# Weight sums moved from GpSimd to VectorE, the gathers of the second pass and the residual loads moved in GpSimd's queue, and prologues reordered, in a four-layer kernel

## The chip, the cores and the metric

The kernel runs on one core of a Trainium2 chip, as one program. Times are device microseconds. Before the change the median of three runs is 1718.79 us (1716.4 to 1720.3). The engines are TensorE (PE), VectorE (DVE), ScalarE (ACT), GpSimd (POOL) and SyncE (SP). Each takes its own instructions in order, and semaphores tie them together.

## The reference

The input x is 32 batches of 64 x 1024 floats. Four layers are added to it in turn:

```
x = x + einsum('bct,bcd->bdt', x, W0[condition])          # L0: a 64x64 matrix per batch
x = x + mlp(x)                                            # L1, below
x = x + s4d(x)                                            # L2: convolution over t, one kernel per channel
x = x + einsum('bct,bcd->bdt', x, W3[subject]) + bias     # L3
mlp:  lora_add(base, inp, A, B) = base + 0.5 * B[id] @ (A[id] @ inp)      (rank 16, id per batch)
      gate = lora_add(x @ W_gate.T, x, ...);  up = lora_add(x @ W_up.T, x, ...)   (1024 -> 2752)
      act  = silu(gate) * up
      out  = lora_add(act @ W_down.T, act, ...)                                    (2752 -> 1024)
s4d:  K from 64 complex modes per channel; y = causal_conv(x, K) + D * x, masked by length
```

All of it is in float32. The MLP is most of the arithmetic: its tokens are the 32 x 64 rows of x.

## The kernel before

**Precision and tiling.** P = 128. The 2048 tokens of the MLP are cut into four chunks of 512 (8 batches each), and two chunks c = 0, 1 make a pass p; there are two passes. Every float32 operand of a matmul is split in two halves: ACT writes the high half, rounded (line 855), DVE subtracts it from the raw value to get the low half, and PE makes three matmuls of each product (`split3`, line 1168). The products of two chunks with two blocks of weights are made in the manner of Strassen, seven products for eight: Q1, Q6, Q5, Q7, Q2, Q3, Q4. DVE makes the sums of weights that this needs, `asum`, from four raw blocks A11, A21, A12, A22 that SP loads.

**The course of a pass.** First a prologue: L0 (`l0`, one pair of batches each), the 64 odd columns of gate and up (`rest_main`, `rest_lora`, `rest_silu`, `rest_out`), and the four LoRA units `unit(p, 0..3)`, x times the A matrices, whose masked results are `t_hl`. Units 0 and 1 are chunk 0, units 2 and 3 chunk 1. Then 21 frames. A frame makes 128 columns of gate and up for both chunks: seven products of 12 matmuls, and small matmuls that add LoRA B (`lora_b`, with `lb_hl`) and gather LoRA A of the down projection (`a_down`). ACT and DVE split the operands of the next frame and evacuate this one. DVE's order in a frame is: lb split, first sum u2, four `asum` sums, t5, splits of Q6 and Q5, u3, splits of Q7 and Q2, g1, split of Q3, and the last sums and products (`frame`, line 1854). After the frames comes the down projection of 78 steps (`DOWN`), in eight segments that alternate between two groups of four PSUM banks (`BANKS`): a product step multiplies 128 columns of act, an adapt step adds LoRA B of the down projection. After pass 1 come the kernel of the S4D layer, its convolution as 64 Toeplitz products, and L3.

**The weight sums.** The down projection needs sums of four blocks of its weights too. Its first 20 sets are prepared during the frames of pass 0: SP loads a set of 128 x 1024 to `wsum`, POOL makes four sums of 128 x 256 and stores them to `ws_dram` (`store_sums`), from which both passes' down steps load them.

**POOL's queue.** POOL also issues, in the order of its code: `wbd` of the first pass (weights of L0), the sixteen gathers of LoRA A of the down projection, one for each batch of the pass (`gather_ad`, line 684), the rows of LoRA B for each frame (`load_lb`, four indirect gathers behind one row step), `wbd1` for L0 of the second pass, the loads of the residual x for the down projection (`residual_in`, to `x0r`), the gathers for the adapt steps (`load_adapt`, to `draw`), and the stores of results. `load_lb(0, f)` waits only until DVE has split the rows of frame f - 1:

```
if f > 0:
    mine = row_b[:, 4 * p:4 * p + 4]
    pool.wait_ge(lb_lo, n_f(p, f, 1))
    pool.tensor_scalar(mine, mine, 1.0, None, ALU.add).then_inc(row_next, 1)
    pool.wait_ge(row_next, p * (NF - 1) + f)
```

The loads of the residual wait for `d_lo`, the count of down steps whose low half DVE has made. SP's loads of down weights and activations have a ring of four raw buffers (`RAW_RING`).

## Time and profile before

| what | value |
|---|---|
| median of three runs | 1718.79 us |
| the profiled execution | 1718.79 us, span 1717.1 us |
| granted PE clock, mean | 0.986 |
| PE busy | 1656.9 us (96%) |
| PE weight load busy | 1420.6 us (83%) |
| DVE busy | 1266.4 us (74%) |
| ACT busy | 709.3 us (41%) |
| POOL busy | 460.5 us (27%) |
| chain that ended last | PE 73%, DVE 11%, DMA 6%, issue 4%, POOL 2%, ACT 2% |

One core's execution was recorded. The span runs from its first to its last instruction, and what lies around it is 1.7 us. "Busy" is the time in which an engine had an instruction of its own under way. The chain is followed back from the last instruction, at each step to what released it. A row of a timeline is a start in us, a duration, the engine, the line of the program, the operation, output and inputs, a count where several stood in a row, and in square brackets the idle time ahead of it with what ended it.

The places in the program by the profile: frames of pass 0 from 99.48 to 542.56, its down projection from 564.98, prologue of pass 1 from 792.60, frames from 828.20 to 1289.2, down projection to 1526, then the convolution and L3.

### The profile page before, as it was taken

The page shows a single profiled execution, that of the slowest core. Times are in us where ns is not written, and L with a number is a line of the kernel's source. Part 1 is how long each engine was busy: PE and PEld are TensorE (multiplying, and loading weights), DVE is VectorE, ACT ScalarE, POOL GpSimd, SP SyncE. Part 2 cuts the span into 40 slices and gives each one's busy share as a digit, 9 for nine tenths or more (in the row PEclk, how much of TensorE's full clock was granted, in tenths as well). Part 3 has the DMA queues.
Part 4 walks back from the last instruction along what each step waited for, and adds up shares of the span by engine and source line. Part 5 has one row for each costly group of instructions (what it writes and reads, how often), then busy time and mean ns, then how long its engine had stood idle before and what let it go on. Part 6 is the DMA issues. An engine that isn't in the chain of part 4 may idle for free.

```text
span 1717.1 us, 27107 instructions
## 1 busy us (share of the span) xinstructions
PE 1656.9 (96%) x8664; PEld 1420.6 (83%) x8664; DVE 1266.4 (74%) x1801; ACT 709.3 (41%) x1075; POOL 460.5 (27%) x525
## 2 busy tenths in 40 slices
PE   6899999999998998999999999999999999989998
PEld 6778888888887877888888888888887787879997
DVE  4877778777874875765777777777758987658887
ACT  4433333333332543433333333333334633346656
POOL 6135654444442010002121222222211100443330
PEclk9999999999999999999999999999999999999999
DMA  8545655554556687775333333333327877667744
GB/s 242 192 149 162 187 177 158 167 158 161 161 162 239 224 280 269 243 268 174 111 119 106 117 119 104 113 119 107 116 94 234 270 245 242 230 244 244 239 167 196
DMA packets 148090, 313.73 MB, mean 183 GB/s; under 512 B 18243, under 2 KB 42979, under 8 KB 146755
## 3 DMA queue, kind: packets, MB, share of 16 engines
q1 hardware_dynamic: 110578, 218.17, 39.2%
q0 software_dynamic: 20176, 63.43, 11.6%
q10 hardware_dynamic: 17280, 31.46, 4.9%
q8 instruction: 27, 0.44, 0.1%
q14 instruction: 29, 0.23, 0.0%
HBM read 249.78 MB, written 69.50 MB: 186 GB/s over the span
## 4 chain that ended last, share of the span: by engine, by line
PE 73%; DVE 11%; DMA 6%; issue 4%; POOL 2%; ACT 2%; SPq 1%; another core or an unknown queue 1%; ACTq 0%; DVEq 0%; POOLq 0%
PE ps L1168 55%; PE ps L1437 5%; PE ps L1206 4%; PE ps L1434 3%; DVE dhl L1915 3%; DMA ysub<-act_dram 2%; DMA draw<-in_bd,row_d 1%; PE ps L1466 1%; POOL wbd L658 1%; PE ps L1247 1%; PE ps L1245 1%; DVE draw L1927 1%; DVE xop L1819 1%; PE ps L1450 1%; ACT dhl L855 1%
## 5 line engine op out<-in xcount | busy, mean ns | idle before, releaser
L1168 PE MATMUL ps<-xop,aop_a 128*128 128x512 f32 x2016 | 474.4, 391 | 0.8 <-DVE aop_a L1842 0.8
L1168 PEld LDWEIGHTS ps<-xop,aop_a 128*128 128x128 f32 x2016 | 373.9, 188 | 75.3 <-issue 1.0
L1168 PE MATMUL ps<-dhl 128*128 128x512 f32 x1680 | 390.4, 393 | 8.5 <-DVE dhl L1915 8.4
L1168 PEld LDWEIGHTS ps<-dhl 128*128 128x128 f32 x1680 | 315.8, 189 | 80.2 <-DVE dhl L1915 14.9
L1168 PE MATMUL ps<-xop,aop_b 128*128 128x512 f32 x1512 | 368.7, 393 | 4.9 <-issue 3.1
L1168 PEld LDWEIGHTS ps<-xop,aop_b 128*128 128x128 f32 x1512 | 280.6, 190 | 60.4 <-issue 5.3
L855 ACT ACTIVATE dhl<-draw 128x1024 fp32r<-128x1024 f32 x156 | 164.6, 1059 | 264.8 <-PE ps L1168 155.1
L1915 DVE TENSOR_TENSOR dhl<-draw,dhl 128x1024 fp32r<-128x1024 f32 x156 | 189.8, 1221 | 78.2 <-ACT dhl L855 76.1
L658 POOL DMA_INDIRECT lb_raw<-in_bgu,row_b x168 | 176.9, 1053 | 76.5 <-issue 38.7
L672 POOL TENSOR_SCALAR row_b<-row_b 128x4 int32<-128x4 int32 x40 | 22.6, 566 | 529.4 <-DVE lb_hl L1859 529.4
L1842 DVE TENSOR_TENSOR aop_b<-raw,aop_b 128x512 fp32r<-128x512 f32 x84 | 61.4, 731 | 81.1 <-ACT aop_b L855 80.9
L855 ACT ACTIVATE aop_a<-asum 128x512 fp32r<-128x512 f32 x84 | 48.6, 625 | 171.0 <-DVE asum L1834 137.4
L1206 PEld LDWEIGHTS ps<-t_hl,lb_hl 128*128 128x128 f32 x672 | 97.6, 190 | 9.9
L1437 PE MATMUL ps<-ug,toep 128*128 128x192 f32 (+5 forms) x768 | 104.0, 286 | 0.0
L1437 PEld LDWEIGHTS ps<-ug,toep 128*128 128x128 f32 x768 | 103.7, 196 | 0.0
L1206 PE MATMUL ps<-t_hl,lb_hl 128*128 128x256 f32 x672 | 100.4, 282 | 0.0
L1884 DVE TENSOR_TENSOR g<-ps,u 128x512 f32<-128x512 f32 x42 | 29.0, 691 | 59.4 <-PE ps L1206 59.4
L1842 DVE TENSOR_TENSOR aop_a<-asum,aop_a 128x512 fp32r<-128x512 f32 x84 | 68.4, 852 | 2.7 <-ACT aop_a L855 2.7
L855 ACT ACTIVATE aop_a<-raw 128x512 fp32r<-128x512 f32 x84 | 52.6, 626 | 42.6 <-PE ps L1168 24.8
L843 POOL COPY ug<-x1s 128x256 f32 x64 | 42.1, 661 | 102.2 <-PE ps L1437 94.9
L968 ACT ACTIVATE g<-ps 128x512 f32<-128x512 f32 x42 | 25.1, 597 | 103.0 <-PE ps L1206 103.0
L1168 PE MATMUL ps<-xop,whl 128*128 128x256 f32 (+1 forms) x360 | 59.6, 326 | 7.6 <-DVE whl L1726 6.1
(240 smaller groups left out, 2307.9 us busy)
## 6 DMA issues: line engine op xcount, KB each, us to landing
raw<-in_wgu SPq DMA_DIRECT2D x168, 256.0 KB
draw<-act_dram SPq DMA_DIRECT2D x140, 256.0 KB
rtoep<-k_dram SPq DMA_DIRECT2D x64, 512.0 KB, 4.4
draw<-ws_dram SPq DMA_DIRECT2D x80, 256.0 KB
draw<-in_wd SPq DMA_DIRECT2D x76, 256.0 KB
ysub<-act_dram SPq DMA_DIRECT2D x60, 256.0 KB
wsum<-in_wds SPq DMA_DIRECT2D x20, 512.0 KB
act_dram<-t ACTq DMA_DIRECT2D x40, 256.0 KB, 2.1
```

The lines of the kernel that those rows point to most:

```text
L658: pool.indirect_dma_start(out=dst, out_offset=None, in_=table, in_offset=bass.IndirectOffsetOnAxis(ap=index, axis=0)).then_inc(landed, 16)
L672: pool.tensor_scalar(mine, mine, 1.0, None, ALU.add).then_inc(row_next, 1)
L843: pool.tensor_copy(ug[:, j, :, :].rearrange("p l (c b) -> p l c b", c=NCH), x1h[:, :, :, :, g * URING + j]).then_inc(ug_ready, 1)
L855: return act.activation(dst, src, ACT.Copy)
L968: act.activation(g0[:, :], ps[:, BA, :], ACT.Silu).then_inc(silu_done, 1)
L1168: ins = pe.matmul(bank, wt, r, start=start and k == 0 and n == 0, stop=stop and k == nk - 1 and n == 2, skip_group_check=True)
L1206: ins = pe.matmul(bank[:, half * HT:half * HT + HT], tile[:, hl, 4 * c + 2 * half + g, :], t_hl[:, c, g, half, :], start=False, stop=stop ...
L1434: pe.matmul(y[:, d * B:], tile[:, j, block], u_hl[:, j, part, 0:n], start=d == 0 and m == 0, stop=False)
L1437: ins = pe.matmul(y[:, d * B:], toep[:, j, block], u[:, 0:n], start=False, stop=d == KB - 1)
L1842: tt(aop(i, 1), a_source(i), f32(aop(i, 0)), ALU.subtract).then_inc(a_lo, 1)
L1884: tt(g1[:, :], ps[:, BC, :], u2[:, :], ALU.add).then_inc(ev, 1)
L1915: tt(hl[:, 1, :, :], draw[s % RAW_RING][:, :, :], f32(hl[:, 0, :, :]), ALU.subtract).then_inc(d_lo, 1)
```

## The change

1. The four weight sums of a set go from POOL to DVE, into `frame`, between the split of Q2 and g1. POOL only stores them. A set is summed in frame v + 1. ACT's wait for the last store is dropped.
2. The sixteen LoRA A gathers of the second pass, which stood in groups of four behind the stores in frames 4 to 7, now stand in one block ahead of `load_lb(0, 1)`.
3. `wbd1` is gathered behind the last store of sums, and not ahead of the last set of sums.
4. The loads of the residual are gated on four steps in a row (24 to 27 in pass 0 for 24, 26, 28, 30), and in pass 1 on steps 6 to 9 for 21, 23, 25, 27.
5. In the prologues the splits of unit 3 stand behind the first rest output, and other operations change places. Units 2 and 3 use the banks of units 0 and 1, with a wait for DVE's mask product (`t_step`), and the bank groups and their waits are others.

```diff
@@ constants @@
-BANKS = ((6, 7, 2, 3), (0, 1, 4, 5))
+BANKS = ((6, 7, 0, 1), (2, 3, 4, 5))
-        UNIT_BANK = ((6, 7, 2, 3), (0, 4, 6, 7))
-        REST_BANK = ((0, 5), (1, 5))
+        TGB = (6, 3)
+        REST_BANK = ((0, 5), (2, 5))
@@ GpSimd, start of the program and frames of pass 0 @@
             load_lb(0, 0)
             pool.wait_ge(ad_gathered, 16 * 2 * CB)
+            gather_ads(1)
             pool.dma_start(len_i[:, :], length.partition_broadcast(P)).then_inc(par_in, 16)
-
-            def store_sums(v):
-
-                a11, a21, a12, a22, s1 = (wsum[:, i, :] for i in range(5))
-                pool.wait_ge(ws_in, 16 * (v + 1))
-                pool.tensor_tensor(s1, a21, a22, ALU.add).then_inc(ws_sum, 1)
...
-                pool.wait_ge(ws_sum, 4 * (v + 1))
-                pool.dma_start(ws_dram[v], wsum[:, 1:5, :]).then_inc(ws_stored, 16)
-
             for f in range(1, NF):
                 load_lb(0, f)
-                if f > 1:
-                    store_sums(f - 2)
-                if 4 <= f < 8:
-
-                    gather_ads(1, *divmod(f - 4, 2))
+
+                pool.wait_ge(ws_sum, 4 * f)
+                pool.dma_start(ws_dram[f - 1], wsum[:, 1:5, :]).then_inc(ws_stored, 16)
             pool.wait_ge(prod, n_f(0, NF - 1, PER_F) + 1)
             for n in range(NQ):
                 rows_of(wbd1[:, n, :], w0[:, :], row_w[:, NQ + n:NQ + n + 1], w0_in[NQ])
-            store_sums(NF - 2)
@@ GpSimd, residual_in @@
-                        pool.wait_ge(d_lo, n_lo(p, at + 2 * i))
+                        pool.wait_ge(d_lo, n_lo(p, at + i))
...
-            residual_in(1, 21)
+            residual_in(1, 6)
@@ ScalarE, pass_ @@
+                lr_split(p)
                 for kh in range(2):
                     unit_hi(p, 2, kh)
-                lr_split(p)
+                if first:
+                    form_hi(0, 4)
+                rest_silu(p, 0)
                 for kh in range(2):
                     unit_hi(p, 3, kh)
-                rest_silu(p, 0)
-                if first:
-                    form_hi(0, 4)
                 act.wait_ge(w_used, p * USED_PASS + 8)
                 a_split(p, 0, Q1)
                 a_split(p, 0, Q6)
+                if first:
+                    form_hi(0, 5)
+                xraw_free(act, p)
+                ad_split(p, -1, None)
                 act.wait_ge(w_used, p * USED_PASS + 9)
                 a_split(p, 0, Q5)
                 a_split(p, 0, Q7)
-                if first:
-                    form_hi(0, 5)
                 rest_silu(p, 1)
-                xraw_free(act, p)
-                ad_split(p, -1, None)
...
                 if first:
-
-                    act.wait_ge(ws_stored, 16 * LEFT)
                     for q in range(NQ):
                         l0_copy(1, q)
@@ TensorE @@
             def unit(p, u):
+                if u >= 2:
+                    pe.wait_ge(t_step, p * T_STEPS + 3 * (u - 2) + 1)
-                bank = ps[:, UNIT_BANK[p][u], 0:HT]
+                bank = ps[:, TGB[p] + half, 0:HT]
...
                     if p == 0:
-                        pe.wait_ge(l0_copied, NQ + (5, 5, 6, 6)[j])
+                        pe.wait_ge(l0_copied, NQ + (5, 5, 7, 7)[j])
                     elif j >= 2:
-                        pe.wait_ge(ev, n_ev(p, NF) - 3)
+                        pe.wait_ge(ev, n_ev(p, NF) - 1)
...
                 pe.wait_ge(x_lo, p * NPROD + 4)
-                if p:
-                    pe.wait_ge(d_ev, n_evd(0, 9, 0))
                 unit(p, 2)
@@ VectorE, frame @@
+            def weight_sums(v):
+
+                a11, a21, a12, a22, s1 = (wsum[:, i, :] for i in range(5))
+                dve.wait_ge(ws_in, 16 * (v + 1))
+                tt(s1, a21, a22, ALU.add).then_inc(ws_sum, 1)
+                dve.wait_ge(ws_sum, 4 * v + 1)
+                tt(a22, s1, a11, ALU.subtract).then_inc(ws_sum, 1)
+                tt(a21, a11, a21, ALU.subtract).then_inc(ws_sum, 1)
+                dve.wait_ge(ws_sum, 4 * v + 2)
+                tt(a12, a12, a22, ALU.subtract).then_inc(ws_sum, 1)
...
                 if not last:
                     a_low(p, f + 1, Q7)
                     a_low(p, f + 1, Q2)
+                if p == 0 and not (isinstance(f, int) and f == 0):
+                    weight_sums(f - 1)
                 dve.wait_ge(prod, n + 6)
                 tt(g1[:, :], ps[:, BC, :], u2[:, :], ALU.add).then_inc(ev, 1)
@@ VectorE, pass_ @@
+                t_unit(p, 0)
+                lr_lo_part(p)
                 for kh in range(2):
                     unit_lo(p, 2, kh)
-                t_unit(p, 0)
                 t_unit(p, 1)
-                lr_lo_part(p)
+                if first:
+                    t4_raw(p)
+                    form_lo(p, 4)
+                rest_out(p, 0)
                 for kh in range(2):
                     unit_lo(p, 3, kh)
...
                 t_unit(p, 2)
-                t_unit(p, 3)
                 sums(p, 0)
                 a_low(p, 0, Q1)
                 a_low(p, 0, Q6)
-                a_low(p, 0, Q5)
-                a_low(p, 0, Q7)
+                t_unit(p, 3)
                 if first:
                     t3_raw(p)
                     form_lo(p, 5)
+                ad_low(p, -1, None)
+                a_low(p, 0, Q5)
+                a_low(p, 0, Q7)
                 rest_out(p, 1)
-                ad_low(p, -1, None)
```

The change puts instructions in another order on POOL and DVE. In the rows below DMA is a transfer that the engine issues, and the brackets hold the semaphores that an instruction waits for. POOL before, from the rows of frame 0 on, is given first; `lb_raw<-in_bgu` are the gathers of LoRA B, the TENSOR_SCALAR on `row_b` is the row step.

```order
L658 DMA lb_raw<-in_bgu,row_b 128x256 [waits x0_stored,x_lo,x_sum]
L658 DMA lb_raw<-in_bgu,row_b 128x256 x3
L716 DMA len_i<-in_length 128x32 [waits ad_gathered]
L672 TENSOR_SCALAR row_b<-row_b 128x4 [waits lb_lo]
L658 DMA lb_raw<-in_bgu,row_b 128x256 [waits row_next]
L658 DMA lb_raw<-in_bgu,row_b 128x256 x3
```

After the change there stand between the first four gathers and the row step four such loops (one is shown), each run four times, with the DMA of `ad_of_batches` in it.

```order
L658 DMA lb_raw<-in_bgu,row_b 128x256 [waits x0_stored,x_lo,x_sum]
L658 DMA lb_raw<-in_bgu,row_b 128x256 x3
L707 UNCONDITIONAL_BRANCH [waits ad_gathered]
L707 ISA
L679 TENSOR_LOAD ids
L679 ISA x2
L684 ISA
L684 DMA ad_of_batches<-in_ad 128x8x48
L707 REGISTER_ALU
L707 COMPARE_AND_BRANCH
```

So sixteen transfers that stood further down now stand ahead of the rows of frame 1. The next place is POOL at the end of the frames of pass 0. Before, from the last rows of LoRA B on:

```order
L658 DMA wbd_68<-in_w,row_w 128x128 [waits products_done]
L658 DMA wbd_68<-in_w,row_w 128x128 x7
L722 TENSOR_TENSOR wsum<-wsum 128x256 [waits ws_in]
L724 TENSOR_TENSOR wsum<-wsum 128x256 [waits ws_sum]
L725 TENSOR_TENSOR wsum<-wsum 128x256
L727 TENSOR_TENSOR wsum<-wsum 128x256 [waits ws_sum]
L729 DMA ws_dram<-wsum 128x1024 [waits ws_sum]
```

After the change:

```order
L658 DMA lb_raw<-in_bgu,row_b 128x256 [waits row_next]
L658 DMA lb_raw<-in_bgu,row_b 128x256 x3
L722 DMA ws_dram<-wsum 128x1024 [waits ws_sum]
L658 DMA wbd_68<-in_w,row_w 128x128 [waits products_done]
L658 DMA wbd_68<-in_w,row_w 128x128 x7
```

The eight gathers of `wbd1` and the last store have changed places. The third place is DVE in the prologue of pass 1; before, from the LoRA rest split (`lr_hl`) to the mask product of unit 2 (`t_87`), where `whl` is a split of a unit and `u_83`, `act_rest` are the rest output:

```order
L1730 TENSOR_TENSOR lr_hl<-lr_raw,lr_hl 128x1024 [waits lr_hi]
L1725 TENSOR_TENSOR whl<-wraw,whl 128x4x4x16 [waits w_hi]
L1726 TENSOR_TENSOR whl<-wraw,whl 128x4x4x16
L1725 TENSOR_TENSOR whl<-wraw,whl 128x4x4x16 [waits w_hi]
L1726 TENSOR_TENSOR whl<-wraw,whl 128x4x4x16
L1777 TENSOR_TENSOR u_83<-g_84,ps 64x512 [waits silu_done]
L1779 CAST act_rest<-u_83 64x512 [waits rest_mul]
L1781 TENSOR_TENSOR act_rest<-u_83,act_rest 64x512 [waits rest_step]
L1741 TENSOR_TENSOR t_87<-ps,mask_51 128x256 [waits w_used]
```

After, from the mask product of unit 1 on:

```order
L1723 TENSOR_TENSOR t_87<-ps,mask_51 128x256 [waits w_used]
L1729 CAST t_hl<-t_87 64x256 [waits t_step]
L1729 CAST t_hl<-t_87 64x256
L1733 TENSOR_TENSOR t_hl<-t_87,t_hl 64x256 [waits t_step] x2
L1759 TENSOR_TENSOR u_83<-g_84,ps 64x512 [waits silu_done]
L1761 CAST act_rest<-u_83 64x512 [waits rest_mul]
L1763 TENSOR_TENSOR act_rest<-u_83,act_rest 64x512 [waits rest_step]
L1707 TENSOR_TENSOR whl<-wraw,whl 128x4x4x16 [waits w_hi]
L1708 TENSOR_TENSOR whl<-wraw,whl 128x4x4x16
L1707 TENSOR_TENSOR whl<-wraw,whl 128x4x4x16 [waits w_hi]
L1708 TENSOR_TENSOR whl<-wraw,whl 128x4x4x16
L1723 TENSOR_TENSOR t_87<-ps,mask_51 128x256 [waits w_used]
```

The split of unit 3 stood ahead of the rest output and stands behind it; ACT's order is changed in the same way.

## Rows read from the trace of the kernel before

**Rows 1.** Windows by stage: wall, then busy us (instructions) of each engine, clock, DMA

```profile
core 0: us, PE busy (x) PEld busy (x) DVE busy (x) ACT busy (x) POOL busy (x), PEclk, DMA share, GB/s
...
99.50:520.60 421.10, 419.32 (x2055) 354.81 (x2054) 330.50 (x457) 157.93 (x266) 196.95 (x206) 1.00 0.52 164
...
828.20:1289.20 461.00, 461.00 (x2267) 390.29 (x2266) 328.48 (x498) 174.27 (x293) 92.78 (x100) 1.00 0.35 113
```

**Rows 2.** Timeline of PE, frames 6 and 7: start, us, engine, line, what, [idle]

```profile
226.33 4.41 PE L1168 MATMUL ps<-xop,aop_b 128*128 128x512 f32 x12 [1.78 <-DVE t L1871]
...
234.94 8.35 PE L1168 MATMUL ps<-xop,aop_a 128*128 128x512 f32 x36
```

**Rows 3.** Timelines of DVE, ACT and PE in steady frames of both passes

```profile
300.86 8.35 PE L1168 MATMUL ps<-xop,aop_a 128*128 128x512 f32 x36
...
304.77 1.05 ACT L855 ACTIVATE lb_hl<-lb_raw 128x1024 fp32r<-128x1024 f32 x1
...
309.31 0.69 DVE L1831 TENSOR_TENSOR asum<-raw 128x512 f32<-128x512 f32 x1 [1.03 <-DMA raw<-in_wgu]
...
312.45 2.31 DVE L1842 TENSOR_TENSOR aop_a<-asum,aop_a 128x512 fp32r<-128x512 f32 x2
...
316.61 0.63 ACT L855 ACTIVATE aop_b<-raw 128x512 fp32r<-128x512 f32 x1
...
970.75 1.34 DVE L1842 TENSOR_TENSOR aop_a<-asum,aop_a 128x512 fp32r<-128x512 f32 x2
```

**Rows 4.** Timeline of POOL at the start: the gathers

```profile
19.27 5.45 POOL L684 DMA_DIRECT2D ad_of_batches<-in_ad  x6
...
45.69 0.88 POOL L684 DMA_DIRECT2D ad_of_batches<-in_ad  x1 [5.19 <-issue]
...
78.19 0.95 POOL L658 DMA_INDIRECT lb_raw<-in_bgu,row_b  x1 [0.31 <-issue]
...
89.33 1.10 POOL L658 DMA_INDIRECT lb_raw<-in_bgu,row_b  x1 [0.30 <-issue]
```

**Rows 5.** Timelines of ACT, DVE and PE in frames 0 and 1

```profile
81.05 1.06 ACT L855 ACTIVATE lb_hl<-lb_raw 128x1024 fp32r<-128x1024 f32 x1 [1.34 <-DMA lb_raw<-in_bgu,row_b]
...
109.82 0.68 DVE L1871 TENSOR_TENSOR t<-ps,u 128x512 f32<-128x512 f32 x1
...
114.53 2.91 PE L1168 MATMUL ps<-xop,aop_b 128*128 128x512 f32 x12
```

**Rows 6.** Timelines of POOL and DVE at the handover of pass 0

```profile
523.77 1.07 POOL L658 DMA_INDIRECT wbd<-in_w,row_w  x1 [7.43 <-PE ps L1168]
...
533.22 0.94 POOL L658 DMA_INDIRECT wbd<-in_w,row_w  x1 [0.30 <-issue]
...
545.05 2.44 DVE L1915 TENSOR_TENSOR dhl<-draw,dhl 128x1024 fp32r<-128x1024 f32 x2 [4.16 <-ACT dhl L855]
...
547.41 0.68 DVE L1895 TENSOR_TENSOR t<-ps,t 128x512 f32<-128x512 f32 x1
```

**Rows 7.** Timelines of PE and DVE in the prologue of pass 1

```profile
807.89 6.05 PE L1168 MATMUL ps<-xop,whl 128*128 128x256 f32 x36 [3.27 <-DVE whl L1726]
...
814.74 12.67 PE L1168 MATMUL ps<-xop,whl 128*128 128x256 f32 x72
...
816.76 0.69 DVE L1781 TENSOR_TENSOR act_rest<-u,act_rest 64x512 fp32r<-64x512 f32 x1
```

**Rows 8.** Timelines of ACT and PE at the first adapt step of pass 0

```profile
658.00 2.95 ACT L855 ACTIVATE dhl<-draw 128x1024 fp32r<-128x1024 f32 x3 [10.83 <-DMA draw<-in_bd,row_d]
...
660.37 3.78 PE L1354 MATMUL ps<-t_hl,dhl 128*128 128x256 f32 x16 [5.55 <-DVE dhl L1915]
```

**Rows 9.** DMA queues in 1320:1340, 1340:1360, 1360:1380: packets, MB, share of 16 engines

```profile
q1 hardware_dynamic: 3757, 5.48, 85.9%
...
q1 hardware_dynamic: 1848, 3.36, 50.4%
...
q0 software_dynamic: 886, 3.15, 46.1%
```

24 lines of the change are left out of this document (7 added, 17 removed).

## The prediction

> **What bounds the kernel now.** The table of windows comes first [rows 1]: in the 21 frames of pass 0 the matmul engine (PE) is busy 419.3 of 421.1 us, in those of pass 1 461.0 of 461.0, at full granted clock. A frame is one fixed row of matmuls, 21.97 us from start to start. So inside frames nothing that VectorE (DVE), ScalarE (ACT), GpSimd (POOL) or SyncE (SP) does costs anything until it makes PE wait. Second, PE's timeline, for the gaps: a whole frame pair shows one, in frame 6 of pass 0, which starts at 209.34: idle 1.78 us, and the next twelve matmuls take 4.41 us where a group of twelve takes 2.75 [rows 2]. The next frame begins at 234.94, 3.6 us late. This is the pattern I use below: a stall of about 2 us or more costs itself and some 1.6 us of slower matmuls. All other room lies at the seams: the two prologues, the handover from frames to the down projection, and the down steps. Third, therefore, the timelines of the other engines at the seams, to see what releases PE there.
>
> **The weight sums.** POOL's four sums per frame go, DVE gets four of 128x256. DVE does a 128x512 sum in 0.69 us [rows 3], so I estimate 0.4 each and 1.6 us a frame. They stand between the split of Q2 and the g1 sum. In the frame that starts at 300.86, ACT's split for Q2 is done at 317.24 [rows 3] and DVE's 0.7 later, so the sums run from about 17.0 to 18.6 us of the frame, and the g1 sum, which started at 18.4, is late by 0.2 us. PE next waits for DVE several us later: 0 us, in 20 frames; if the cover were gone, 0.2 a frame. The two splits of DVE beside POOL's sums are no longer slowed. That pair takes 2.31 us in pass 0 and 1.34 in pass 1 [rows 3]; this buys slack, not time, PE being full. The Trainium skill, SBUF — State Buffer, "SBUF: two separate sides", says that a VectorE operation with two SBUF inputs and a GpSimd operation that reads SBUF exclude each other for a whole instruction. By that rule alone the change would win time wherever DVE sets the end; by the rows it sets none inside frames.
>
> **POOL's queue.** This is where the change bites. POOL now issues, behind the gathers of lb(0) (last one ends 79.14 [rows 4]), all sixteen gathers of the second pass, and only then lb(1). The first sixteen took from 19.27 to 46.57, 27.3 us; the first six went at 0.91 each [rows 4]. Bounds for the block: 14.6 us (all at 0.91) and 32 us (2.0 each). I take 28, the row of the same sixteen. Then lb(1): four gathers at 1.4 [rows 4] and 0.8 for the row step, 6.4: issued by about 114.5; lb(0) reached ACT 1.9 us after its last issue (81.05 [rows 5] against 79.14), so lb(1) lands near 116.5 (102 to 121). In the old order it had long landed when ACT came to it, 3.9 us into a frame, at about 103.4. ACT and DVE are in order: behind the late lb split stand ACT's copy of p1, DVE's u2, the four asum sums and t5. From the landing that is 1.05 + 1.22 + 0.6 + 0.6 + 2.5 + 0.7 = 6.7 us. PE needs t5 for the product Q3 of frame 1, which began at 114.53; t5 was ready at 110.5 [rows 5]. It is now ready near 123.2: 9 us lost (0 to 14). Frame 0 loses some 2 us too, since the raw blocks for frame 1 now share the DMA engines with the gathers, and my prologue reckoning below is late by 1 to 3 there; lb(1) is not made later by it, so this lies inside the 9.
>
> In steady frames lb(f+1) now stands behind the store of sums f-1, which waits for DVE: sums done at 18.6, store 0.6, row step and gathers 6.4, landing 1.9: 27.5, or 5.5 us into the next frame, where ACT takes lb at 3.9 (304.77 less 300.86) [rows 3]. The chain above then gives t5 at 12.2; PE wants it at 15.0, and asum waits until 8.45 for raw block A22 anyway [rows 3]. Slack: lb may land up to 8.3. So 0, and 1 us a frame for each us beyond.
>
> What goes: the gathers between stores in frames 3 to 6, which held back the store of frame 5 and led to the stall in frame 6: -3.6 us [rows 2].
>
> **Handover of pass 0.** The eight wbd gathers ended at 534.16 and the last sums were made behind them. Now the store of sums 19 stands first. It waits for DVE, which makes them behind u3 at about 533.3 to 535.0; store to 535.7, eight gathers at 1.32 (523.77 to 534.16) to 546.2, landing 548.2. DVE then adds the identity (1.2), does the two splits (2.4) that before were done by 547.4, and t5 comes at 551.9 in place of 547.41 [rows 6]. PE's second transposed product waits for that t5: +4.5 us (3 to 6.5). ACT's wait for the last store is dropped, and gives 0: it was over long before ACT got there, behind act_hl at 552.
>
> **Prologues.** The split of unit 3 now stands behind rest_out on both engines. In pass 1 PE went from the rest LoRA product straight on at 814.74 [rows 7]. Now: silu until 815.5, rest_out's three operations until 817.45 (the last begins at 816.76 [rows 7]), first half of the split 0.75: 818.2, +3.5 us, and with slower matmuls as after 807.89 (6.05 us for 36 matmuls that take 4.55 at full speed [rows 7]) up to 5. I take 4.2. Units 2 and 3 reuse the banks of 0 and 1 and wait for DVE's first mask product: it runs 4 us ahead. In pass 0 the same order costs PE some 6 us by 68.9, but the end of frame 0 hangs on raw blocks and DVE, as said.
>
> **Down steps.** The residual loads of pass 0 are now gated on steps 24 to 27, not 24, 26, 28, 30, so the first adapt gather leaves POOL some 9 us earlier. It landed at 658.0, and PE stood 5.55 us and then ran 3.78 for the 2.08 of other adapt steps [rows 8]. But the 16 DMA engines had little room: the eight loads (4.2 MB) take 12.3 us of all engines, by 3.15 MB in 46.1% of 20 us [rows 9], the gather is at their end in the same queue, and they start at step 24 as before. Bounds: 0, and 7.3 (all gone); I take -2.5. In pass 1 they move from step 21 to steps 6 to 9, ahead of the ten steps with three loads each, in which SP's queue alone fills 85.9% [rows 9]. Free there: 14% of 27.5 us, 3.9; in steps 6 to 9 about 4 more (SP alone 50.4% where a step has two loads [rows 9]). Missing: 12.3 - 7.9 = 4.4. Bounds 0 (the ring of four hides it) and 8.4; I take +4.5. The Trainium skill, DMA: Bandwidth & Descriptors, "Queues, rings and completion order", has each DMA engine take turns between its queues packet by packet; the two even shares of 1360 to 1380 agree with it. By that rule SP has half for 24.6 us where it needs 18.3, and is 6 us short; the sum would be 1.5 higher.
>
> **Banks.** At the start of the down steps of pass 1 the third bank is freed by the last add and not by t5: four operations of 0.69 later, less the 1.4 us of matmuls into the first two banks, partly where PE waits anyway: +0.6 (0 to 1.5). The other bank swaps move waits of the same length.
>
> **Sum.** 9 - 3.6 + 4.5 + 4.2 - 2.5 + 4.5 + 0.6 = +16.7 us. The profiled execution took 1718.79 us (span 1717.1), which is also the median of the three runs. So 1735.5.
>
> **Rivals.** R1, lb falls out of its slack in every frame of pass 0: for it, wsum, three raw blocks, the act stores and now lb all land within 7 us around the frame's start, some 2.6 MB; against it, 2.8 us of slack. If lb lands at 9.3, each of 19 frames gains 1 us: 1754. R2, the burst of pass 1 is hidden by the four-deep ring and the first prologue costs nothing: 4.5 less, 1731. For it: PE has no gap in those steps now; against it, DVE was full there and had nothing in hand. R3, on the other side: POOL's queue is faster than its first pass showed. If the sixteen gathers go at the 0.91 of the first six, lb(1) lands near 103 and is in time: from a landing of about 107 on nothing is lost but the 2 us of frame 0. With it the adapt gather is in time too: 16.7 - 7 - 4.8 = +4.9, and with the burst of pass 1 hidden +0.4: 1719, not slower. Against it: of the 26 gathers issued while DVE was busy all had 0.7 us or more before them. R4, the sixteen gathers hit a full ring, as the last of the first pass did (5.19 us [rows 4]), later than I count: 5 more, 1741.
>
> **Chances.** Forecast 0.52, R1 0.12, R2 0.17, R3 0.05, R4 0.12, other 0.02. The range reaches from below R2 to above R4 and part of the way to R1: 1726 to 1749. Below 0.2%, 3.4 us, this kernel's runs can't tell a change. Only R3 and a chance pile of lower bounds end there: faster 0.03, same 0.05, slower 0.92.
>
> **What would show it.** In the new profile: POOL's sixteen gathers in one block from 79, lb split on ACT in frame 1 near 116, PE idle twice in frame 1 with 9 us in all; no gap in frame 6; frame starts 21.97 apart from frame 2 on; wbd landing near 548; a gap before unit 3 in both prologues; a shorter wait at the first adapt step; new gaps at steps 10 to 20 of pass 1. Wrong if frame 1 starts Q3 before 118, if frames are longer than 22 us, or if the ysub loads of pass 1 arrive on time.

## The result and the profile after

The changed kernel took 1781.3 us, median of four runs (1780.0 to 1784.6), against 1718.3 before: a ratio of 1.0369, 95% interval 1.0351 to 1.0389. The forecast was 1735.5, range 1726 to 1749. The direction was right and the size was not: 63 us in place of 16.7. Its profiled execution took 1782.2 us.

From the page of the profile after: the span, the busy time of each engine, and the shares of the chain that ended last.

```profile
span 1780.7 us, 27132 instructions
...
PE 1667.6 (94%) x8664; PEld 1422.4 (80%) x8664; DVE 1256.3 (71%) x1881; ACT 706.8 (40%) x1075; POOL 379.8 (21%) x445
...
PE 49%; DVE 7%; DMA 5%; issue 2%; POOL 2%; ACT 1%; SPq 1%; another core or an unknown queue 0%; DVEq 0%; ACTq 0%
```

POOL is busy 81 us less. DVE, which got eighty operations more, is busy 10 us less than before, and yet everything is later. The windows of the changed kernel, cut where PE starts frame 1, frame 20, the down steps, the prologue of pass 1, frame 20 of pass 1 and the convolution, answer to [rows 1]; columns are as there.

```profile
0.00:106.12 106.12, 78.16 (x428) 70.65 (x429) 66.91 (x109) 41.36 (x58) 47.91 (x64) 0.89 0.72 217
106.12:571.31 465.19, 427.55 (x2055) 353.25 (x2054) 319.45 (x532) 155.26 (x265) 101.54 (x117) 1.00 0.44 142
571.31:622.91 51.60, 41.50 (x246) 37.77 (x245) 23.56 (x36) 15.18 (x19) 11.69 (x13) 0.87 0.57 201
622.91:844.01 221.10, 217.88 (x987) 180.01 (x986) 155.36 (x137) 96.39 (x88) 27.50 (x34) 1.00 0.80 267
844.01:1323.46 479.45, 472.57 (x2355) 402.06 (x2353) 339.36 (x532) 176.78 (x305) 97.04 (x102) 0.99 0.34 112
1323.46:1591.00 267.54, 249.54 (x1231) 203.84 (x1229) 200.81 (x237) 102.62 (x105) 50.20 (x56) 0.99 0.69 231
1591.00:1780.70 189.70, 180.41 (x1376) 174.81 (x1376) 150.81 (x302) 119.19 (x237) 43.95 (x62) 0.97 0.60 210
```

The same cuts in the kernel before, and my terms beside them. Two of the rows of before are the handover and the down steps of pass 1:

```profile
520.59:564.98 44.39, 39.08 (x247) 35.26 (x245) 22.19 (x31) 14.56 (x18) 11.72 (x13) 0.96 0.60 216
...
1267.21:1528.69 261.48, 250.53 (x1230) 205.06 (x1228) 200.73 (x237) 102.45 (x105) 49.47 (x56) 0.99 0.72 236
```

| stretch | before | after | moved | forecast |
|---|---|---|---|---|
| start to frame 1 | 99.48 | 106.12 | +6.6 | +2 |
| frames 1 to 19 of pass 0 | 421.11 | 465.19 | +44.1 | 7 - 3.6 = +3.4 |
| frame 20, handover | 44.39 | 51.60 | +7.2 | +4.5 |
| down steps of pass 0 | 227.62 | 221.10 | -6.5 | -2.5 |
| prologue and frames 0 to 19 of pass 1 | 474.61 | 479.45 | +4.8 | +4.2 |
| frame 20 and down steps of pass 1 | 261.48 | 267.54 | +6.1 | +5.1 |
| convolution and L3 | 188.41 | 189.70 | +1.3 | 0 |

The moves add up to 63.6 us, the difference of the spans. Without the second line they are 19.5, and the forecast without it is 13.3. So one line carries most of the error: PE is still at full granted clock there, and stands idle 37.6 of 465 us.

**A frame after the change.** PE's frames start at 277.37 and 301.70, 24.3 apart. Timelines of PE, DVE, POOL, SP and ACT over that piece (start, us, engine, line, what, idle ahead of it), in the order in which the work goes round:

```profile
294.68 3.00 PE L1150 MATMUL ps<-xop,aop_b 128*128 128x512 f32 x12 [1.61 <-DVE t L1864]
...
293.87 0.68 DVE L1864 TENSOR_TENSOR t<-ps,u 128x512 f32<-128x512 f32 x1
294.47 1.28 DVE L1824 TENSOR_TENSOR aop_a<-asum,aop_a 128x512 fp32r<-128x512 f32 x2
...
298.94 0.42 DVE L1845 TENSOR_TENSOR wsum<-wsum 128x256 f32<-128x256 f32 x1
...
299.65 0.59 POOL L722 DMA_DIRECT2D ws_dram<-wsum  x1 [17.83 <-DVE wsum L1845]
...
302.74 0.33 SPq L490 DMA_DIRECT2D wsum<-in_wds  x1
303.61 4.28 SPq L464 DMA_DIRECT2D raw<-in_wgu  x4
...
300.91 1.05 POOL L658 DMA_INDIRECT lb_raw<-in_bgu,row_b  x1 [0.28 <-POOL row_b L672]
...
304.77 1.38 POOL L658 DMA_INDIRECT lb_raw<-in_bgu,row_b  x1 [0.30 <-issue]
...
312.21 1.06 ACT L839 ACTIVATE lb_hl<-lb_raw 128x1024 fp32r<-128x1024 f32 x1 [5.53 <-DMA lb_raw<-in_bgu,row_b]
...
318.18 0.68 DVE L1864 TENSOR_TENSOR t<-ps,u 128x512 f32<-128x512 f32 x1
318.99 3.01 PE L1150 MATMUL ps<-xop,aop_b 128*128 128x512 f32 x12 [1.61 <-DVE t L1864]
```

From t5 (293.87) to the next t5 (318.18) it is 24.31 us, and PE follows: before Q3 it waits for t5. The way round has four legs: end of t5 to the last sum 4.8 us (the splits of DVE that stand between, u3, and the sums); last sum to the last of the four gathers 6.8; from there to ACT's start, which is the landing, 6.3 on average (5.8 to 6.6 in the steady frames); ACT's split and DVE's operations to the end of t5 6.65. The sum is 24.55, and 19 frames in 465.19 us are 24.48 each. Nothing in the loop is PE's. ACT stands 5.5 us for the landing, POOL 17.8 for the sums: each engine waits for another, and none is busy throughout.

**What runs beside the landing.** SP reloads `wsum` for the next set only when the store of this one has landed, so the reload at 302.74 shows that the store, issued at 299.65, had landed by then. That is 3.4 us before POOL was through with the last gather at 306.15. In all steady frames the store landed 2.8 to 3.6 us after its issue. From the end of the last gather to the landing of the rows (306.15 to 312.18) the queues of SP (q1), ACT (q10) and POOL (q0) moved, in packets, MB and share of the 16 DMA engines:

```profile
q1 hardware_dynamic: 593, 1.25, 64.7%
q10 hardware_dynamic: 265, 0.50, 21.3%
q0 software_dynamic: 109, 0.27, 12.1%
```

### The profile page after: what moved, and what is told of

Its sections match the earlier page's. It is cut to its first block, busy times and chain, and to the rows that moved or that the text cites. A ratio compares the mean times of both kernels' runs of the same rounds, so it can differ in the third digit from the quotient of the medians.

```text
span 1780.7 us, 27132 instructions
## 1 busy us (share of the span) xinstructions
PE 1667.6 (94%) x8664; PEld 1422.4 (80%) x8664; DVE 1256.3 (71%) x1881; ACT 706.8 (40%) x1075; POOL 379.8 (21%) x445
## 4 chain that ended last, share of the span: by engine, by line
PE 49%; DVE 7%; DMA 5%; issue 2%; POOL 2%; ACT 1%; SPq 1%; another core or an unknown queue 0%; DVEq 0%; ACTq 0%
PE ps L1150 34%; PE ps L1419 5%; DMA ysub<-act_dram 4%; PE ps L1416 3%; DVE dhl L1910 2%; PE ps L1190 2%; POOL wbd L658 2%; PE ps L1448 1%; DMA draw<-in_bd,row_d 1%; DVE draw L1922 1%; PE ps L1432 1%; PE ps L1163 1%; PE ps L1231 1%; PE ps L1229 1%; ACT dhl L839 1%
## 5 line engine op out<-in xcount | busy, mean ns | idle before, releaser
L1852 DVE TENSOR_TENSOR lb_hl<-lb_raw,lb_hl 128x1024 fp32r<-128x1024 f32 x42 | 51.5, 1225 | 124.4 <-ACT lb_hl L839 124.4
L839 ACT ACTIVATE lb_hl<-lb_raw 128x1024 fp32r<-128x1024 f32 x42 | 44.2, 1053 | 113.8 <-DMA lb_raw<-in_bgu,row_b 113.8
L722 POOL DMA_DIRECT2D ws_dram<-wsum x20 | 11.7, 586 | 351.2 <-DVE wsum L1845 351.2
L1150 PE MATMUL ps<-xop,whl 128*128 128x256 f32 (+1 forms) x360 | 65.0, 347 | 17.5 <-DVE whl L1708 16.1
L1150 PEld LDWEIGHTS ps<-xop,whl 128*128 128x128 f32 x360 | 58.3, 218 | 23.7 <-issue 16.3
L1922 DVE TENSOR_TENSOR draw<-draw,ysub 128x512 f32<-128x512 f32 x60 | 41.3, 689 | 41.0 <-DMA ysub<-act_dram 40.8
```

Source lines behind the costliest of these rows:

```text
L839: return act.activation(dst, src, ACT.Copy)
L1150: ins = pe.matmul(bank, wt, r, start=start and k == 0 and n == 0, stop=stop and k == nk - 1 and n == 2, skip_group_check=True)
L1852: tt(lb_hl[:, 1, :, :], lb_raw[:, :, :], f32(lb_hl[:, 0, :, :]), ALU.subtract).then_inc(lb_lo, 1)
L1922: tt(b, b, ysub[n % 2][:, :], ALU.subtract).then_inc(diff_done, 1)
```

## The experiments

Theory L was that this loop sets the frame wherever it is longer than PE's 21.97 us. The main rivals: D, that DVE's own order became too long; T, that DMA traffic makes the rows late whatever the order is.

**a1_store_behind**: the rows of the next frame ahead of the store of the sums.

```diff
+            def store(v):
+                pool.wait_ge(ws_sum, 4 * (v + 1))
+                pool.dma_start(ws_dram[v], wsum[:, 1:5, :]).then_inc(ws_stored, 16)
...
             for f in range(1, NF):
                 load_lb(0, f)
...
-                pool.wait_ge(ws_sum, 4 * f)
-                pool.dma_start(ws_dram[f - 1], wsum[:, 1:5, :]).then_inc(ws_stored, 16)
+                if f > 1:
+                    store(f - 2)
+            store(NF - 2)
```

> The changed kernel, but POOL issues the LoRA B rows of the next frame ahead of the store of this frame's sums, as the kernel before did; the sums stay on DVE. Theory L (a closed loop): in the changed kernel sums, store, row step, gathers, landing (6.1 us), ACT's split, DVE's split and DVE's chain up to t5 and the sums form a loop of 24.3 us, longer than PE's frame of 21.97, and it sets the frame. Here the rows no longer wait for the sums: frames of pass 0 go back to 21.97, 19 x 2.34 = 44 us less than the changed kernel, 1737. Theory D (DVE's own order became too long with 1.6 us more in each frame): frames stay near 24.3 and the time near 1781. Theory T (traffic of DMA delays the landing of the rows whatever the order): frames between 22.5 and 24, time 1750 to 1775.

Measured 1736.4, ratio 1.0091 (1.0059 to 1.0124). Frames 1 to 19 in one window:

```profile
106.18:524.98 418.80, 417.75 (x2055) 353.56 (x2054) 326.23 (x533) 158.40 (x266) 101.91 (x119) 1.00 0.49 159
```

That is 46.4 us less than after the change, with the sums still on DVE. D falls: the frames are at 21.97. T falls as it stood, "whatever the order": here the rows land 1.8 us after the last gather (1.8 to 2.2), as in the kernel before. That traffic lengthens the landing in the changed kernel is another matter, and a3 and a4 bear on it. The frame 6 stall of before [rows 2] is gone too; 1.3 us of frame 1 remain.

**a2_sums_after_u3**: the changed kernel, `weight_sums` moved up by the splits of Q7 and Q2, to just behind u3.

> The changed kernel, with the four sums on DVE moved ahead of the splits of Q7 and Q2 (two operations, 1.2 us, leave the stretch between t5 and the last sum). Theory L: the loop is 24.3 - 1.2 = 23.1 us, the frames follow, 19 x 1.2 = 23 less than the changed kernel: 1758. Theory D: DVE does the same work, no gain: 1781. Theory T: the landing depends on traffic, not on when the rows are issued: a gain under 10.

Measured 1746.3, ratio 1.0150 (1.0133 to 1.0167): 35 less than the changed kernel, where L had said 23. The frames average 22.39 us. From trace to trace the leg of the moved operations fell by 1.2 us, the landing from 6.3 to 5.8 and the leg through POOL from 6.8 to 6.4 (the last gather of a group takes 0.94 in place of 1.38 us). So the loop shrank by 2.1, and 19 x 2.1 is the 40 us by which the frames of the trace are shorter. The direction was L's, but the legs aren't independent of when they run: beside this landing SP's queue moved 0.8 to 1.0 MB, and not 1.1 to 1.3.

**a3_rows_first**: POOL waits for the sums as after the change, but the rows are issued first, the store behind.

```diff
             for f in range(1, NF):
+                if f > 1:
+                    pool.wait_ge(ws_sum, 4 * (f - 1))
                 load_lb(0, f)
...
-                pool.wait_ge(ws_sum, 4 * f)
-                pool.dma_start(ws_dram[f - 1], wsum[:, 1:5, :]).then_inc(ws_stored, 16)
+                if f > 1:
+                    pool.dma_start(ws_dram[f - 2], wsum[:, 1:5, :]).then_inc(ws_stored, 16)
+            pool.wait_ge(ws_sum, 4 * (NF - 1))
+            pool.dma_start(ws_dram[NF - 2], wsum[:, 1:5, :]).then_inc(ws_stored, 16)
```

> The changed kernel; POOL waits for the sums as there, but then issues the rows first and the store behind them. The same gate, only the store's 512 KB and its 0.6 us of issue leave the loop. Theory L with the store ahead in the same queue as the reason of the late landing: the landing falls from 6.1 to about 4 us, the loop to 24.3 - 0.6 - 2 = 21.7, frames at 21.97, time about 1738. Theory L with the rest of the traffic (wsum reload, raw blocks, act stores) as the reason: landing 6.1, frames 23.7, 1770. Theory D: 1781.

Measured 1800.8, ratio 1.0464 (1.0442 to 1.0486), worse than the change itself; every theory missed. Timelines of POOL, ACT and SP in a3, and the one queue beside POOL's that moved anything from 336.66 to the landing at 339.25:

```profile
335.64 1.02 POOL L658 DMA_INDIRECT lb_raw<-in_bgu,row_b  x1 [0.30 <-issue]
336.66 0.59 POOL L723 DMA_DIRECT2D ws_dram<-wsum  x1
...
339.28 1.06 ACT L842 ACTIVATE lb_hl<-lb_raw 128x1024 fp32r<-128x1024 f32 x1 [1.40 <-DMA lb_raw<-in_bgu,row_b]
...
q10 hardware_dynamic: 265, 0.50, 52.4%
...
341.14 0.33 SPq L490 DMA_DIRECT2D wsum<-in_wds  x1
...
345.84 0.63 ACT L842 ACTIVATE aop_a<-raw 128x512 fp32r<-128x512 f32 x1 [5.02 <-DMA raw<-in_wgu]
```

The landing fell more than expected: 2.6 us from the last gather to ACT here (2.3 to 3.7 over the frames) against 6.3. The rows themselves landed after 1.8 to 2.7 us. The run was meant to tell the store's place in the queue from the rest of the traffic, and it can't, as it moved both: SP's reload waits for the store, so with the store behind the rows SP's queue moved nothing while they landed, in every frame. The traces speak for the traffic: in the changed kernel the store had landed before the last gather was through, and a4 below has frames with the store ahead and a short landing.

But now another loop is longer: SP's reload of `wsum` comes at 341.14, and the raw blocks of the next frame stand behind it in SP's queue. ACT stands 5.0 us for its raw block, and the frames average 25.4 us. Some of that is slower matmuls: PE is busy 439 us in frames 1 to 19, at a granted clock of 0.96, where the changed kernel has 428 at 1.00. Who shortens one loop has to look for the next.

**a4_before_sums_store_ahead**: the kernel before with the sums on DVE and the store ahead of the rows. Its expectation has `wbd1` "as in the kernel before"; the edit makes it otherwise: the loop now stores the last set too, so `wbd1` is gathered behind the last store, as in the changed kernel.

> The kernel before, with only the sums moved to DVE and each store of sums ahead of the next frame's rows; gathers of pass 1 still in groups of four behind the stores of frames 4 to 7, prologues, residual gates and banks as before. Theory L: the loop in 15 frames 24.3 (+2.3 each, 35 us), in the four with gathers ahead of the rows 24.3 + 4 x 1.65 = 31 (+9 each, 36 us), less the stall of frame 6, and wbd1 as in the kernel before: 1718 + 35 + 36 - 4 = 1785. If the prologues or the block of gathers made the loss instead, it stays within 10 us of 1718. Theory D: 1718 + 44 = 1762.

Measured 1782.8, ratio 1.0349 (1.0328 to 1.0371), 2 us from what L gave. The nearness is in part luck: in the trace the frames 1 to 19 lost 57.7 us, where L had 67, and the handover lost 7.2, as in the changed kernel, which L hadn't counted. Still the steady frames are 24.1 to 25.1 us long without the prologues, the block or the banks. Its frames 5 to 8 take 27.1 to 29.2 us, for the 31 expected: there four gathers of LoRA A stand in the loop too. By this the block of gathers is not the culprit, as it kept them out of it.

The same four frames tell the store from the traffic. The store stands ahead of the rows in them too, but the four gathers between give SP's queue time to move its blocks: beside the landing it moved 0.1 to 0.2 MB, and ACT had the rows 2.4 to 3.7 us after the last gather. In the other steady frames of a4 it moved 1.2 to 1.3 MB, and ACT had them after 6.0 to 6.8.

**f2_sums_after_t5**: the changed kernel, the sums straight behind t5.

> The changed kernel with the four sums on DVE straight behind t5, so that 3.3 us (six operations) leave the loop. Theory L: 24.5 - 3.3 = 21.2 us, under PE's 21.97, so the loop no longer sets the frame: frames at 21.97, 44 us less than the changed kernel, 1737, as a1, though each store still stands ahead of the rows. If the time fell with the loop below 21.97 too, or if the store's place cost something by itself: not 21.97 but 21.2, or above 22.5 (1748 or more).

Measured 1729.4, ratio 1.0051 (1.0031 to 1.0070). PE's and ACT's timelines:

```profile
282.51 8.35 PE L1150 MATMUL ps<-xop,aop_a 128*128 128x512 f32 x36
304.49 8.35 PE L1150 MATMUL ps<-xop,aop_a 128*128 128x512 f32 x36
326.46 8.35 PE L1150 MATMUL ps<-xop,aop_a 128*128 128x512 f32 x36
...
308.40 1.04 ACT L839 ACTIVATE lb_hl<-lb_raw 128x1024 fp32r<-128x1024 f32 x1
```

From 128.70 to 524.22, 18 frames, each is 21.97 us; ACT hardly waits for the rows (1.9 us in those 18 frames, against 102 in the changed kernel), though every store still stands ahead of them; they land 4.4 to 6.4 us after the last issue, and ACT takes them up when its own order comes to them, mostly after 6.4 to 7.1. This is the point from which it decides: a loop of 24.5 makes frames of 24.5, one under 21.97 costs nothing. f2 even lies below the 1737 expected; its interval overlaps that of a1, whose four runs lie between 1730.3 and 1740.8.

**b1_before_dve_sums**: the kernel before with only the sums on DVE, every store behind the rows.

> The kernel before with nothing but the four sums moved to DVE; every store of sums stays behind the next frame's rows, gathers of pass 1 in frames 4 to 7. Theory L: no loop, frames at 21.97; POOL has 3 us less to do in each frame, so the stall of frame 6 goes (3.6 us): 1716 to 1717, in the profile a frame 7 that starts 3.6 us earlier. Theory D (DVE's order is too long with the sums): at least 0.2 us a frame more, 4 us, 1724 or above.

Measured 1724.5, ratio 1.0029 (1.0012 to 1.0045): slower, and I had expected faster. The time is the one that theory D gave (1724 or above), but of its "0.2 us a frame" nothing is there: frames without gathers are 21.97. The four frames with gathers behind a store have a gap, since there the four gathers stand between the sums and the next rows, and the store went 21.5 us into a frame (209.24 from 187.71), where POOL's own sums let it go at 17.3 and DVE's at 18.9 in frames without gathers. The first two:

```profile
180.69 3.01 PE L1159 MATMUL ps<-xop,aop_b 128*128 128x512 f32 x12 [0.33 <-DVE t L1873]
204.26 3.01 PE L1159 MATMUL ps<-xop,aop_b 128*128 128x512 f32 x12 [1.34 <-DVE t L1873]
```

The four cost 5.2 us in frame starts where before had lost 3.6. The next loss stands in the handover, 3.4 us longer than before: 1.2 us more of PE's idle time, and 2.2 of slower matmuls, at a granted clock of 0.89 for 0.96.

```profile
521.95:569.79 47.84, 41.30 (x246) 37.48 (x245) 23.62 (x35) 14.54 (x18) 8.83 (x9) 0.89 0.57 203
```

It is not the price of the sums, as e3 has them on DVE too and takes 44.56 us there; f1, with the sums on POOL, takes 47.07 at 0.89. Why the clock falls further in some runs is open. The later stages differ both ways by up to 1.7 us.

**c1_old_prologue_order**: a1 with ACT's and DVE's order in both prologues as before.

> a1_store_behind with the order of ACT and DVE in both prologues as in the kernel before; banks, PE's waits, the block of gathers, wbd1, residual gates as in a1. Theory G (the block of gathers fixes the landing of the rows of frame 1 near 115.5, and with it Q3 of frame 1 at 122): frame 0 starts near 69 in place of 77, but frame 1 waits that much longer for the rows, pass 0 gains 0 to 1 us; pass 1 gains the gap before unit 3 (3.5 to 4.8): 4 to 5 less than a1 in all, about 1732. Theory P (the prologue alone costs): Q3 of frame 1 comes 6.6 us earlier too, and all is about 11 less than a1: 1725.

Measured 1729.8, ratio 1.0064 (1.0046 to 1.0081), 4.6 below a1 by the two ratios (each against the kernel before on its own chip). The two intervals overlap, so the times alone don't show it, and the traces have to. In the trace of c1 pass 0 is 2.1 us ahead of a1's at frame 20, though frame 0 started 8.7 earlier, and the prologue of pass 1 is 4.4 shorter. That is theory G, nearly.

**c3_residual1_late**: a1 with the residual loads of pass 1 at steps 21 to 27 as before (`residual_in(1, 21)`, two steps apart).

> a1_store_behind with the residual loads of pass 1 gated on steps 21, 23, 25, 27 as in the kernel before; those of pass 0 stay at 24 to 27. Theory R (the burst at steps 6 to 9 costs the 6.1 us that the down steps of pass 1 grew by): the new gaps of PE at steps 10 to 20 are gone, down steps of pass 1 back within 1 us of the kernel before, 6 less than a1: 1730. Rival B (banks and the wait on the last add at the start of those steps): the loss stays, 1736.

Measured 1726.1, ratio 1.0031 (1.0015 to 1.0048): 10.3 less than a1 by the ratios, and clear of a1's interval. PE's timeline of the changed kernel at the early down steps of pass 1; in c3 no gap stands between 1303.91 and 1370.44, in the kernel before none between 1296.61 and 1358.55.

```profile
1373.92 3.02 PE L1150 MATMUL ps<-dhl 128*128 128x512 f32 x12 [1.17 <-DVE dhl L1910]
1381.00 4.59 PE L1150 MATMUL ps<-dhl 128*128 128x512 f32 x12 [4.06 <-DVE dhl L1910]
1386.24 3.03 PE L1150 MATMUL ps<-dhl 128*128 128x512 f32 x12 [0.65 <-DVE dhl L1910]
1390.28 17.16 PE L1150 MATMUL ps<-dhl 128*128 128x512 f32 x72 [1.01 <-DVE dhl L1910]
```

So theory R holds: the gaps come from the burst. The start of the steps (PE waits 1.35 for the last add, in a1 and in c3) is the banks' part. From frame 20 of pass 1 to the convolution c3 takes 259.0 us and a1 271.0, but both lie at the edge of what their kind shows: the seven traces with the early loads take 267.5 to 271.0 there (mean 268.9), the nine with the late ones 258.7 to 262.4 (mean 260.3), with new banks or old. The burst costs some 8.6 us.

**c4_wbd_first**: a1 with the eight gathers of `wbd1` ahead of the last store, and ACT's wait for it put back.

> a1_store_behind with the eight gathers of wbd1 ahead of the last store of sums, as in the kernel before (and ACT's wait for that store put back). Theory W (the gathers wait for DVE's last sums): wbd1 lands 6 us earlier, t5 comes as before, the handover of pass 0 gets back 6 to 7 us: 1729.5. Rival (the bank swaps or the missing POOL sums made the handover longer): under 2 us, 1735.

Measured 1730.8, ratio 1.0067 (1.0045 to 1.0090), 4.1 below a1 by the ratios, again with intervals that overlap. From the start of frame 20 to the down steps a1 takes 48.87 us, c4 44.71, the kernel before 44.39. That is theory W, with 4.2 us in the trace and not 6 to 7. Here are the handover of a1, and DVE's wait for wbd1 in the changed kernel:

```profile
524.98:573.85 48.87, 39.56 (x247) 35.82 (x245) 23.53 (x35) 14.56 (x18) 8.23 (x9) 0.93 0.56 199
...
600.30 1.23 DVE L1505 TENSOR_TENSOR wbd<-wbd,ident 128x1024 f32<-128x1024 f32 x1 [9.83 <-DMA wbd<-in_w,row_w]
```

**e1_residual0**: the kernel before, only the residual loads of pass 0 at steps 24 to 27.

> The kernel before with one edit: the residual loads of pass 0 gated on steps 24 to 27 in place of 24, 26, 28, 30 (pass 1 as before). Theory A (the earlier adapt gather, and that alone, made the down steps of pass 0 6.5 us shorter in the changed kernel): PE's wait at the first adapt step falls from 5.55 to about 1, down steps 6 us shorter, 1719.5 - 6 = 1713.5. Rival (it was the absence of POOL's other work, or the banks): no change, 1719.5.

Measured 1714.6, ratio 0.9968 (0.9955 to 0.9981): faster than the kernel before. PE at the first adapt step, in e1, against the 5.55 us and 3.78 of [rows 8]:

```profile
657.25 2.17 PE L1354 MATMUL ps<-t_hl,dhl 128*128 128x256 f32 x16 [1.30 <-DVE dhl L1915]
```

**e2_gather_a_frame**: e1, with one of the sixteen gathers in each of the frames 4 to 19.

```diff
-                if 4 <= f < 8:
-                    gather_ads(1, *divmod(f - 4, 2))
+                if 4 <= f < 20:
+                    c, r = divmod(f - 4, CB)
+                    half, b = divmod(r, HB)
+                    gather_ad(1, c, half, b, lora_key(1, c, half, b))
```

> e1_residual0, and of the sixteen LoRA A gathers of pass 1 one in each of the frames 4 to 19, in place of four in each of the frames 4 to 7; sums stay on POOL, each store behind the rows. Theory L: what held POOL back in frame 6 was four gathers (7 us) ahead of the next sums; with one (1.7 us) no frame stalls: 3.6 us less than e1, 1710. Rival (the stall of frame 6 comes from something else there): as e1, 1713.5.

Measured 1710.0, ratio 0.9941 (0.9926 to 0.9955). Frames 1 to 19, to set beside pass 0 in [rows 1]:

```profile
100.02:517.51 417.49, 417.49 (x2054) 353.53 (x2053) 332.67 (x457) 158.64 (x266) 196.14 (x206) 1.00 0.51 166
```

PE has no gap left there, and the stall of frame 6 was the four gathers'. This is the fastest version of the study, beside e3: better than both kernels.

**e3_e2_dve_sums**: e2 with the sums on DVE, stores behind the rows.

> e2_gather_a_frame with the four sums on DVE (stores still behind the rows). It asks what the move of the sums is worth by itself, where nothing else hides it: inside frames nothing (0), at the handover of pass 0, where DVE makes the last set, 0 to 2.5 us later: 1710 to 1712.5. If relief of DVE and POOL from each other were worth something: under 1708. If DVE's order is hurt: above 1714.

Measured 1710.7, ratio 0.9942 (0.9927 to 0.9957). The move of the sums, put where nothing depends on them, is worth nothing either way. DVE's pair of splits is relieved all the same: 1.28 us in the frame of the changed kernel shown above for 2.31 in [rows 3]. The Trainium skill, SBUF — State Buffer, "SBUF: two separate sides", says that a VectorE operation with two SBUF inputs and a GpSimd operation that reads SBUF hold each other off; those two rows agree with it, and the time shows that it bought slack only.

**e4_four_undone**: the changed kernel with a1, c1, c3 and c4 together.

> The changed kernel with four things undone: rows ahead of the store of sums (a1), prologue order (c1), residual loads of pass 1 (c3), wbd1 ahead of the last store (c4). Left of the change: sums on DVE, the block of gathers, the residual gates of pass 0, the banks. If the four prices add (44 + 4.7 + 10.4 + 4.2 of the changed kernel's 63): a1's +15.7 less 19.3 gives 3.6 below the kernel before, 1716. If they overlap (one late thing hides another): 1719 to 1724.

Measured 1719.5, ratio 0.9992 (0.9977 to 1.0007), so 1.4 us below before, between 4.0 below and 1.2 above. The interval holds the 3.6 of prices that add, and the lower end of prices that overlap; it can't tell them apart. Either way the four edits together undo the loss. What is left of the change is a gain of 6 at the adapt step and a loss at the start, which the next run shows.

**f1_block_alone**: e1 with the block of sixteen gathers ahead of the rows of frame 1.

> e1_residual0 with the sixteen gathers of pass 1 in one block ahead of the rows of frame 1, as in the changed kernel, and nothing else (sums on POOL). By the prediction's working: frame 1 waits for the rows, 9 us (0 to 14), less the stall of frame 6, 3.6: 1714.6 + 5.4 = 1720, and the gap of PE stands in frame 1. By what e4 showed (a gap of 9.63 us in frame 0): raw blocks for frame 0 and 1 share the DMA engines with the gathers, the gap stands in frame 0, 6 to 7 us in all, less 3.6: 1717 to 1718.

Measured 1716.3, ratio 0.9977 (0.9965 to 0.9989), 1.5 above e1 by the ratios, with intervals that overlap; the price of the block is read from the trace. PE, DVE and ACT in frames 0 and 1:

```profile
96.78 5.49 PE L1168 MATMUL ps<-xop,aop_b 128*128 128x512 f32 x12 [9.51 <-DVE t L1871]
...
93.44 0.69 DVE L1831 TENSOR_TENSOR asum<-raw 128x512 f32<-128x512 f32 x1 [4.07 <-DMA raw<-in_wgu]
...
115.25 1.06 ACT L855 ACTIVATE lb_hl<-lb_raw 128x1024 fp32r<-128x1024 f32 x1 [4.83 <-DMA lb_raw<-in_bgu,row_b]
```

The gap of 9.51 us (5.42 in e1) stands in frame 0: DVE waits there 4.07 us for a raw block (0.59 in e1), while from 84 to 95 us POOL's queue moves 1.75 MB for 0.52. Frame 0 takes 36.57 us for 31.36 in e1. The rows come at 115.25, and as frame 1 starts at 106.61, they hold PE for only 0.3. Frame 3 starts 8.0 us later than in e1, and frame 20 4.2 later, as the stall of frame 6 is gone.

## Why the prediction missed

- **POOL's queue, steady frames: the step that failed.** "In steady frames" gave the rows a landing at 27.5 us, 5.5 into the next frame, with slack up to 8.3, and so 0. Three numbers of it against the trace: the way from the last sum to the last issue 7.0, measured 6.8; the landing 1.9, measured 6.3; the end of the sums 18.6, measured 22.0. The mis-sized term is the landing. Its 1.9 came from one row of frame 0 [rows 5]; in the steady frames of the kernel before it is 1.8 as well, as nothing else moves then. In the new place SP's reload of `wsum`, which the store's landing lets go, and the four raw blocks run beside the rows: 1.1 to 1.3 MB of SP's queue and 0.5 of ACT's. Rival R1 named this very traffic, and the sum charged nothing for it. With SP's queue idle ACT had the rows after 2.6 us (a3), with it busy after 6.3. With 6.3 in the prediction's own sum the rows land 9.9 into the frame, past the 8.3, and rival R1 is the forecast.
- **The form of the argument failed as well.** R1 priced each us beyond the slack once: at a landing of 9.3, 1 us a frame, 1754; at 9.9 that price gives 1.6 a frame, 1766, still 15 short. But sums wait for DVE, DVE for the rows, the rows for the sums. When t5 moves, the sums move with it (to 22.0 us into the frame), and the next rows too. It has to be added up as a loop: 4.8 + 6.8 + 6.3 + 6.65 = 24.55. Every one of these but the landing can be worked out from the trace of before. With the 1.9 the loop is 20.2 and costs nothing, so the landing decided alone, and I gave it no bounds beyond 2.8 us of slack.
- **Frame 1, "9 us (0 to 14)".** The landing was right to 1 us (116.5 forecast, 115.54 on ACT) by errors that cancel: the block took 24.3 us for 28, the last issue ended at 112.2 for 114.5 (the prediction's own terms add up to 113.5), and the landing took 3.4 for 1.9. The place was wrong: PE lost the time in frame 0 (frame 1 starts 5.9 us later than before in e4 and 6.9 later than e1 in f1, by raw blocks) or through the late prologue, and only 1.3 in frame 1. In all it is +8.0 to the start of frame 2, against 9, so the size came out by other waits than the working had.
- **Frame 6, -3.6.** Gone, as said: a1's frames are 2.3 us shorter than before with the 1.3 of frame 1 in them.
- **Weight sums on DVE, 0.** Right (e3), 1.55 us a frame for the 1.6 estimated.
- **Handover, +4.5 (3 to 6.5).** 7.2 in the changed kernel, 4.5 in a1, of which c4 gets 4.2 back. The mechanism holds. Of the 2.7 us that the changed kernel loses beyond a1, 0.8 are idle time of PE and 1.9 slower matmuls, at a granted clock of 0.87 for 0.93.
- **Prologue of pass 1, +4.2.** 4.8; the gap before unit 3 is 3.46 where 3.5 was worked out. **Pass 0:** 8.4 us to the start of frame 0 where I gave 6, and frame 0 takes most of it back, as what it waits for comes no earlier: undone in c1, 2.1 us are left at frame 20.
- **The other rivals.** R3 needed sixteen gathers at 0.91; only the first seven went so. R4's wait showed once, ahead of the last gather (4.56 us), within the 24.3; that a full ring is its cause no row shows. R2 fell with c3. The 0.6 for the banks stands at the start of the down steps of pass 1: 1.35 us for the last add, in place of 0.87 for a split.
- **Down steps.** The adapt gather gave 5.9 of the 7.3 possible (e1: wait 5.55 to 1.30, matmuls 3.78 to 2.17) and not 2.5: that the DMA engines had little room didn't hold the gather back. Burst and banks cost 6.1 in the changed kernel (267.54 us from frame 20 to the convolution for 261.48); over all traces the early loads cost 8.6. My 4.5 (0 to 8.4) was low. The Trainium skill's rule, DMA: Bandwidth & Descriptors, "Queues, rings and completion order", that each DMA engine takes its queues in turn, gave 6.0 for the burst by the prediction's estimate. That is nearer than my 4.5 and low too; a1 lies at 9.6 and the changed kernel at 6.1 within the spread of 3.5 us that traces with the early loads show.

Without the frames the lines of the table miss by 4.6, 2.7, 4.0, 0.6, 1.0 and 1.3 us. The down steps of pass 0 came out lower than forecast and the others higher, so these errors partly cancel.

## What to carry to other kernels

When an edit makes the instruction that feeds frame f + 1 wait for something late in frame f, add up the whole way round through every engine and queue, landing included: the period is that sum or the busiest engine's, whichever is longer, and a us off the longer is a us off every iteration. Take the landing time of a transfer from a place where the same traffic runs beside it, not from an idle one, and ask what the new order lets go at that moment. The cure is the order of issue: keep transfers that the next iteration needs ahead of waits for this one's last results (a1: 46 us), and spread fillers thinly (e2).

## What the runs showed of the hardware

- Four indirect gathers of 128 KB each in POOL's queue landed 1.8 us after the last issue where the other queues moved nothing (before, a1), 1.8 to 2.7 with up to 0.5 MB of ACT's queue beside them (a3), and 5.8 to 6.6 with 1.1 to 1.3 MB of SP's queue beside them as well (after). A 512 KB store ahead of them in the same queue didn't do it by itself: it had landed 2.8 to 3.6 us after its issue, and with four other gathers between (a4) ACT had the rows after 2.4 to 3.7.
- The sixteen gathers in a row went at 0.88 us for the first seven and then mostly at 1.6 apart, and the last waited 4.6: 24.3 us in all. While such a block ran, DVE waited 4.07 us for a raw block of another queue (f1), for 0.59 without it (e1).
- Stalls of PE of 1.61 us in the frames after the change left the next twelve matmuls at 3.0 us; after 5.19 us of idle time in frame 0 they took 4.82.
- A reload that waits in SP's queue for a store holds up every transfer behind it: ACT stood 5.0 us a frame for a raw block in a3.
